# Hot scatter of a graph network: a PSUM bank per tick instead of per stream, for the keys that are spread over the partitions

## The edit

- A spread now takes one tick of all four streams (four pieces of 128 keys, 512 columns) into `bank[k]`, where it took four ticks of one stream (512 columns) into `bank[s]`. VectorE reads piece `s` of bank `k` instead of piece `k` of bank `s`.
- The spreads of ticks 2 and 3 are issued behind the products of tick 0 of the same turn; those of ticks 0 and 1 of the next turn behind the products of ticks 2 and 3. Before, the spread of each stream for the next turn was issued behind that stream's product in tick 3.
- The four loads of key lines for a turn wait once, for all spreads of the turn before, instead of each for its stream's.
- Counts read into registers outside of the loops are read with `value_load` and its bounds instead of the multi-load helper.

```diff
 def hot_rows(j, ticks, following):
+    wait(sp, hot_spread, j * K)
     for s in range(ticks[0]):
-        wait(sp, hot_spread, j * HB + (s + 1 - HB))
         sp.dma_start(key_line[:, s, :], ...).then_inc(hot_key_in[s], 16)
...
-def hot_spreads(j, s):
-    pe.wait_ge(hot_key_in[s], j * 16 + (key_loads[s] + 16))
-    pe.matmul(bank[s][:, :], ones_f[0:1, :], key_line[:, s, :], start=True, stop=True).then_inc(hot_spread, 1)
+def hot_spreads(j, k, streams):
+    for s in range(streams if k == 0 else 0):
+        pe.wait_ge(hot_key_in[s], j * 16 + (key_loads[s] + 16))
+    pe.matmul(bank[k][:, 0:streams * P], ones_f[0:1, :], key_line[:, 0:streams, k * P:(k + 1) * P], start=True,
+              stop=True).then_inc(hot_spread, 1)
...
 def hot_prods(j, ticks, following):
     for k, streams in enumerate(ticks):
         for s in range(streams):
...
-            if k == K - 1 and s < following:
-                hot_spreads(j + 1, s)
+        if k == 0:
+            for ahead_ in range(2, len(ticks)):
+                hot_spreads(j, ahead_, ticks[ahead_])
+        if k >= 2 and following:
+            hot_spreads(j + 1, k - 2, HB if following == HB else LAST_TICKS[k - 2])
...
-for s in range(HB):
-    hot_spreads(0, s)
+for k in range(2):
+    hot_spreads(0, k, HB)
...
-v.wait_ge(hot_spread, j * HB + (s + 1))
-v.scalar_tensor_tensor(out=pair_eqs[:, r, :], in0=bank[s][:, k * P:(k + 1) * P],
+v.wait_ge(hot_spread, j * K + (k + 1))
+v.scalar_tensor_tensor(out=pair_eqs[:, r, :], in0=bank[k][:, s * P:(s + 1) * P],
...
-scattered = loaded(pe.engine, turns_by[0:1, 3:4], 1, TURNS * 16, "sixteen for each turn")[0]
+scattered = pe.value_load(turns_by[0:1, 3:4], min_val=0, max_val=TURNS * 16)
```

More of the change, by code:

```diff
@@ L563, in all_steps @@
             eng.wait_ge(regs_ready, 2)
-            return loaded(eng.engine, step_total[0:1, 0:1], 1, STEPS + NG, "the kernel writes one of two numbers",
-                          STEPS + TAIL_STEPS)[0]
+            return eng.value_load(step_total[0:1, 0:1], min_val=STEPS + TAIL_STEPS, max_val=STEPS + NG)
         def before(total, k, m):
@@ L688, in _ @@
             used = used_turns(mybir.EngineType.SP)
-            scattered = loaded(mybir.EngineType.SP, turns_by[0:1, 3:5], 2, TURNS * 16, "sixteen for each turn")
+            scattered = [sp.value_load(turns_by[0:1, i:i + 1], min_val=0, max_val=TURNS * 16) for i in (3, 4)]
             def zero_piece(table, at, n, parts):
@@ L1755, in gather_pass @@
                 used = used_turns(mybir.EngineType.PE)
-                halves = loaded(pe.engine, turns_by[0:1, 0:3], 3, TURNS // 2 + 1, "half of the turns each")
-                scattered = loaded(pe.engine, turns_by[0:1, 3:4], 1, TURNS * 16, "sixteen for each turn")[0]
+                halves = [pe.value_load(turns_by[0:1, i:i + 1], min_val=0, max_val=TURNS // 2 + 1) for i in range(3)]
+                scattered = pe.value_load(turns_by[0:1, 3:4], min_val=0, max_val=TURNS * 16)
                 by_uses = [scattered + n * (K * 16 * (ph - 1)) for n in halves]
```

## The program it belongs to

```python
dst = jnp.minimum((12500 * jax.random.uniform(key, (200000,)) ** 2.0).astype(jnp.int32), 99999)
_o = jnp.argsort(dst, stable=True)
src, dst = src[_o], dst[_o]
...
def _L0_gnn_ref(node_features, edge_index, edge_values, W, b):
    row, col = (edge_index[0], edge_index[1])          # row = src, col = dst
    vals = jnp.where(row != col, edge_values, 0.0) ** 2
    wx = node_features @ W.T + b
    messages = vals[:, None] * wx[col]
    temp = jax.ops.segment_sum(messages, row, num_segments=n_nodes)
    return wx * temp
...
x = _layernorm(x + _L0_gnn_ref(x, edge_index, edge_weight, L0_gnn_W, L0_gnn_b), axis=-1)
```

## Where the time went without the edit

| what | value |
|---|---|
| median of 3 runs | 12613.94 us (12610.46 to 12633.85) |
| span of the profiled execution | 12620.5 us |
| GpSimd (POOL) busy | 8923.1 us, 71% |
| TensorE (PE) busy | 9549.9 us, 76% |
| VectorE (DVE) busy | 4897.8 us, 39% |
| ScalarE (ACT) busy | 1738.7 us, 14% |

### Profiler output for the unedited kernel

The page is one execution under the profiler, slowest core; times in us unless marked ns, Lnnn a source line. Parts: engine busy times, 40 slices in busy tenths (PEclk is TensorE's granted clock), DMA queues, the critical chain, the costliest instruction groups (busy, mean ns, idle before and its releaser), DMA issues. The chain is left out here.

```text
span 12620.5 us, 166294 instructions
## 1 busy us (share of the span) xinstructions
PE 9549.9 (76%) x37162; PEld 5843.8 (46%) x37163; DVE 4897.8 (39%) x18947; ACT 1738.7 (14%) x4396; POOL 8923.1 (71%) x8364
## 2 busy tenths in 40 slices
PE   5777777788767777655555666589997999879997
PEld 3444444322465555534344444444444544445554
DVE  3333333455324333333334444433333333334443
ACT  1111111222221000000000111011110000012221
POOL 1888888877306777677776777677776777767776
PEclk6555555677788998777776877799998999989998
DMA  8999999899985555344444555488885888767775
GB/s 299 228 220 222 221 221 220 143 116 113 161 185 125 121 120 120 90 109 109 110 103 109 143 141 144 113 250 254 256 253 159 257 255 254 221 183 235 236 231 152
DMA packets 2877824, 2271.86 MB, mean 180 GB/s; under 512 B 1207763, under 2 KB 2650960, under 8 KB 2877494
## 3 DMA queue, kind: packets, MB, share of 16 engines
q1 hardware_dynamic: 2402300, 1630.55, 43.5%
q0 software_dynamic: 443536, 623.45, 25.9%
q10 hardware_dynamic: 31722, 15.04, 0.4%
HBM read 1536.88 MB, written 760.24 MB: 182 GB/s over the span
## 5 line engine op out<-in xcount | busy, mean ns | idle before, releaser
L1774 PE MATMUL bank<-work 128*128 128x512 f32 x4704 | 2139.9, 598 | 157.4 <-DMA work<-t_pairs 108.7
L1149 POOL DMA_INDIRECT ring<-t_types,stage x1692 | 1602.5, 947 | 661.4 <-issue 504.0
L1124 POOL DMA_INDIRECT t_sums<-ring,stage x1124 | 1743.7, 1551 | 438.3 <-issue 252.9
L2373 DVE TENSOR_TENSOR acc<-acc,bank 128x128 f32 x1686 | 481.9, 286 | 3826.3 <-PE bank L1794 3731.0
L1149 POOL DMA_INDIRECT ring<-t_x,stage x1128 | 1081.5, 959 | 922.3 <-ACT stage L1343 584.4
L1794 PE MATMUL bank<-ring 128*128 128x128 f32 x6768 | 1071.9, 308 | 637.7 <-DMA ring<-t_x,stage 307.4
L1794 PEld LDWEIGHTS bank<-ring 128*128 128x128 f32 x6768 | 966.5, 215 | 1009.1 <-issue 486.3
L1774 PEld LDWEIGHTS bank<-work 128*128 128x128 f32 x4704 | 853.6, 191 | 1032.6 <-issue 894.3
L2396 DVE TENSOR_SCALAR ring<-iota_f,meta_low 128x128 f32<-128x128 f32 x4496 | 1015.5, 306 | 1.8 <-DVE acc L2411 1.3
L1149 POOL DMA_INDIRECT more_rows<-t_types,stage x840 | 827.1, 985 | 255.9 <-issue 253.8
L1649 PE MATMUL bank<-aux 128*128 128x128 f32 x2248 | 528.0, 411 | 549.1 <-ACT aux L1275 548.8
(11 more groups left out here) (397 smaller groups left out, 14478.4 us busy)
## 6 DMA issues: line engine op xcount, KB each, us to landing
work<-t_pairs SPq DMA_DIRECT2D x588, 1024.0 KB, 6.0
t_pairs<-acc SPq DMA_DIRECT2D x560, 640.0 KB
work<-t_pairs SPq DMA_DIRECT2D x588, 256.0 KB, 4.0
t_types<-work SPq DMA_DIRECT2D x208, 512.0 KB, 7.4
work<-t_types SPq DMA_DIRECT2D x294, 256.0 KB
aux<-t_pairs SPq DMA_DIRECT2D x196, 256.0 KB, 4.9
work<-t_x SPq DMA_DIRECT2D x110, 256.0 KB
ring<-t_types,stage POOLq DMA_INDIRECT x1692
```

The source lines that it names most:

```text
L1124: pool.indirect_dma_start(TAB[k], bass.IndirectOffsetOnAxis(ap=stage[:, u:u + 1], axis=0), msg[:, u, :], None, compute_op=ALU.add).then_in ...
L1149: pool.indirect_dma_start(gathered[par][u], None, table, bass.IndirectOffsetOnAxis(ap=stage[:, par * U + u:par * U + u + 1], axis=0)).then ...
L1774: mm = pe.matmul(o, dense_t[:, tile, k_ * D:(k_ + 1) * D], dense_b[:, half, :, k_ * HALF:(k_ + 1) * HALF], start=first and k_ == 0, stop=e ...
L2373: v.tensor_tensor(into, into, bank[q][:, 0:P], ALU.add).then_inc(added, 1)
```

## Timing with the edit

New time over old: 0.9922, so faster.

| | before | after |
|---|---|---|
| median | 12616.51 us (12610.46 to 12633.85, 4 runs) | 12519.69 us (12515.68 to 12531.87, 4 runs) |
| ratio | 1 | 0.9922, 95% interval 0.9910 to 0.9934 |
| span of the profiled execution | 12620.5 us | 12514.0 us |
| hot stage, first indirect DMA to the last one's end | 926.2 us | 825.0 us |
| granted TensorE clock from 2375 to 3185 us | 0.76 | 0.86 |

What follows compares the result with a forecast made beforehand. The prediction took GpSimd to bound the hot stage for most of its length. From 12613.9 us it took off 85 us of GpSimd's waiting for indices, giving about 12530 us, with a range of 12508 to 12575 us.

Steps and rivals of the forecast that it cites:

- GpSimd bounds the stage, and its 98.9 us of waiting for indices are what can be had: Hot stage, 926 us: GpSimd bounds most of it; of its 98.9 us idle for ScalarE's indices, 80 to 90 go.
- What follows moves forward by as much: Behind the hot stage: everything moves forward by the 80 to 90 us, as tables are read only when all has landed.
- The low clock gets shorter because the spreads stand apart: TensorE at a turn's end: steadier work between two ticks, so shorter stretches at the low clock; no size given.
- Even if the clock still falls, the four ticks of product buffers carry GpSimd over most of it: Hot stage: four ticks of product buffers should carry GpSimd over most of a remaining clock fall; no separate size given.
- VectorE has its keys before it asks for them, and the spreads fill a gap in which TensorE would wait anyway: Turn's end: early keys, spreads where TensorE waits anyway; before, VectorE idles 2.9 us for keys, then TensorE 2.1 us.
- Register loads cost a few us at most: Count reads into registers: the single register loads cost a few us at most.
- TensorE at 0.50 for the whole stage would make it slower: Hot stage: 43 us per turn, about 1200 us instead of 926, kernel near 12890 us; chance of slower 0.04.

## Review

### Why the prediction was right, and which step of it was not

**The main cause of the gain** is that TensorE's four spreads (the products that bring the keys to all partitions) no longer stand one behind each product of a turn's last tick. With the banks left as they were and only the four spreads moved together behind the last product, the kernel took 12530.7 us against 12617.3 us: 87 of the 97 us. With the new banks, where VectorE waited for hardly a key, the same alternation took 12564.7 us and the spreads together 12516.5 us: 48 us (39 us by the ratios to the kernel before that ran beside each), although VectorE waited 104 us for keys with the spreads together and 11.5 us with them alternated. What alternation costs is the clock: in most turns the granted clock falls from 1.00 to 0.50 while products and spreads alternate, and it stays there into the next tick. Take the stretch from the first product of a turn's last tick to the first product of the next turn. With the new banks and the alternation it took 8.9 us in the one turn where the clock stayed at 1.00, and 12.5 us in the mean of 25 turns at a mean clock of 0.71; with the spreads together it took 10.7 us at 0.86. This is the fall of the clock, in windows of 4 us of the kernel before (length; busy of PE, PEld, DVE, ACT, POOL; granted clock, DMA share, GB/s):

```profile
2844.00:2848.00 4.00, 4.00 (x9) 1.31 (x8) 1.63 (x6) 1.09 (x2) 3.39 (x3) 0.66 1.10 150
2848.00:2852.00 4.00, 4.00 (x7) 1.19 (x6) 0.95 (x4) 0.54 (x1) 3.39 (x3) 0.50 1.04 122
2852.00:2856.00 4.00, 4.00 (x7) 1.19 (x6) 1.29 (x4) 0.54 (x2) 2.48 (x2) 0.50 1.02 121
2856.00:2860.00 4.00, 2.07 (x3) 0.50 (x2) 1.32 (x7) 0.10 (x2) 2.65 (x2) 0.50 0.78 89
```

TensorE is busy for 4.00 of 4.00 us while the clock falls (as far as the profile shows, which models where a matmul ends). GpSimd, at 3.39 of 4.00 us where it is fed, drops to 2.48 and 2.65 at the end of it: it waits 2.26 us there for ScalarE's indices, since the products that it scatters come too late. The Trainium skill, TensorE: Matmul & The Clock Gate, Part 1: The HAM clock gate, says that activity releases a clock that is throttled by default, with the two levels 1.2 and 2.4 GHz; the trace agrees on the two levels, 0.50 and 1.00 (0.66 is the mean of a window in which it fell). The Trainium skill, TensorE: Matmul & The Clock Gate, HAM oscillation, sums the rule up as no long idle gaps of TensorE. By that rule the clock would have stayed up here, where the trace shows no gap, and the measurement decides: it fell to 0.50.

Point by point:

- *GpSimd bounds the stage, and its 98.9 us of waiting for indices are what can be had.* Right. The wait is gone and the stage is 101 us shorter, at 825 us, which is GpSimd's own time. I expected 80 to 90 us of it to go; all went, which fits a gain of 97 us where 85 us were forecast.
- *What follows moves forward by as much.* Right: the total fell by 97 us.
- *The low clock gets shorter because the spreads stand apart.* Right in direction, 0.76 to 0.86 in the stage, and the larger thing, though the prediction gave it one sentence and no term of the sum. It doesn't need the spreads apart from each other: with all four in one block behind the last tick the clock was 0.84 and the time 12516.5 us.
- *Even if the clock still falls, the four ticks of product buffers carry GpSimd over most of it.* Only partly so. With the new banks and the alternation kept, nearly all keys came in time and the clock was 0.78: GpSimd still waited 40.9 us for its indices, and only 53 of the 97 us came. The rest came only with the shorter low clock.
- *VectorE has its keys before it asks for them, and the spreads fill a gap in which TensorE would wait anyway.* This happened (104 waits for keys in mid-stage became none), but as the reason for the whole gain it was wrong. Where VectorE waited 3.9 us for keys once per turn, with all spreads in one block behind the last tick, the kernel took 12516.5 us, no more than the change itself at 12519.7 us. Keys that are hardly ever late, with the alternation kept, brought 60 us (VectorE reads a constant) or 53 us (bank per tick, alternated). So late keys cost much only on top of the low clock, which itself makes them later, as a spread takes 2.07 instead of 1.12 us at it. The two gains don't add up: 53 us and 87 us alone, 97 us together. My reading is that both take from the same room: nothing is lost as long as TensorE's turn is no longer than GpSimd's, about 30 us (825 us for 27.5 turns), and TensorE's was 34.3 us before and 30.4 us with the new banks and the spreads together.
- *Register loads cost a few us at most.* Right: 12612.74 against 12613.02 us with the new count loads alone.
- *TensorE at 0.50 for the whole stage would make it slower.* It didn't happen. The risk of a badly placed spread was real, though: with each tick's spread one tick ahead instead of two, the kernel took 13107.6 us. VectorE then waited for a spread at all of the 111 ticks, and the clock was 0.67.

Not settled: what draws the clock down. A spread uses one row of the array (1x512 with a column of ones), a product all 128; that the spreads do it fits the rows, but no run here gave the spreads more rows at the same place. Spreads in one block don't keep the clock up either: it falls behind them, in 34 times at 0.50 of some 8 us each between 2375 and 3185 us, where the kernel before has 26 of 15.0 us. And in one turn with the new banks and alternated spreads it stayed up through the whole stretch (its spreads at 2834.21 to 2840.90 us took 1.12 us each), so where the stretch falls in time matters as well.

### What to carry to other kernels

Read the granted clock beside the busy share: an engine that is busy throughout can still be the slow one, and the count of instructions done per window shows it (1702 against 1906 in the same 810 us at the same busy time). Where the clock falls while small products with few rows stand one between each two dense ones, try them together behind the block before anything is redone in the layout of the buffers; here that alone was worth 87 of 97 us. And a wait that shows up in the trace once per turn may be free where each unit has room for it; at every tick it may cost far more than the change gains, as the 13107.6 us show, so test the placement, not only the presence, of a producer.

### What the hardware showed that I had not expected

- The clock fell while the trace shows no idle time of TensorE: in the kernel before from 2844 to 2852 us it was busy 8.00 of 8.00 us and the granted clock went from 1.00 to 0.50. A spread then took 2.07 us instead of 1.12 us, a product 1.86 instead of 1.02 us.
- The same products and spreads, alternated, took 8.9 us in a turn in which the clock stayed at 1.00 and 15.5 us at a mean of 0.54 in the turn before it.
- Four spreads in one block took 3.69 us at the full clock, 0.92 us each; one alone took 1.12 us.
- GpSimd's indirect DMAs in full flow needed 1.55 us and 0.31 us between two of them, 440 in 825 us. Their median was 1.55 us in the kernels with a clock of 0.76 and of 0.86 alike.
